# Both small radial layers as four products on parts of the PE array, and the softmax's small products in other banks

### What is the reference?

```python
h = relu(layernorm(x))                       # 12500 x 128
message = (h @ w_src + b_src)[src] + (h @ w_dst)[dst]
r = silu(edge_attr_32 @ fc_w1 + fc_b1)       # 400000 x 32 -> 64
r = silu(r @ fc_w2 + fc_b2)                  # 64 -> 64
r = r @ fc_w3 + fc_b3                        # 64 -> 128
message = message * edge_weight1 * r
message = message @ w_sep + b_sep            # 128 -> 256: 8 heads x (16 alpha + 16 value)
score = einsum(smooth_leaky_relu(alpha), alpha_dot)
att = segment_softmax(score, dst)
out = segment_sum(value * att, dst)
return x + out @ w_proj + b_proj
```

### What was edited?

In `z1` and `z2` the products on zero-padded 128x128 weights become four products each, one for each quarter of the tile's 512 edges, every one on its own rows and columns of the PE array (`tile_position`); their results lie in two banks of z_ps, 128 columns in each. The weights w1 and w2 are stored as 64 columns, once for each row part, without zeros. The bank misc_ps is given up: the softmax's small products go to free columns of rad_ps behind the aggregate's, and the transposes of its weights (`turn_weights`) to free columns of z_ps, in step 10 after the alpha product. PE waits for h1 ahead of the alpha product instead of behind it, for rads ahead of the softmax's products, and in the steps after those for VectorE to have read them. ScalarE copies the turned weights in step 10 instead of step 11.

```diff
         unsorted = sb("unsorted", [1, 1], i32)
-        w1 = sb("w1", [P, 2, P])
-        w2 = sb("w2", [P, P])
+        w1 = sb("w1", [P, FC])
+        w2 = sb("w2", [P, FC])
         w3 = sb("w3", [P, C])
...
-        z_ps = ctx.enter_context(nc.psum_tensor("z_ps", [P, 512], f32))
+        z_ps = ctx.enter_context(nc.psum_tensor("z_ps", [P, 2, 512], f32))
         xT_ps = ctx.enter_context(nc.psum_tensor("xT_ps", [P, 512], f32))
         a_ps = ctx.enter_context(nc.psum_tensor("a_ps", [P, 512], f32))
         v_ps = ctx.enter_context(nc.psum_tensor("v_ps", [P, 512], f32))
         sc_ps = ctx.enter_context(nc.psum_tensor("sc_ps", [P, 512], f32))
-        misc_ps = ctx.enter_context(nc.psum_tensor("misc_ps", [P, 512], f32))
         rad_ps = ctx.enter_context(nc.psum_tensor("rad_ps", [P, 2, 512], f32))
-        PS = [v[:, :] for v in (z_ps, xT_ps, a_ps, v_ps, sc_ps, misc_ps)] + [rad_ps[:, 0], rad_ps[:, 1]]
+        PS = [z_ps[:, 0], z_ps[:, 1], rad_ps[:, 0], rad_ps[:, 1]] + [v[:, :] for v in (xT_ps, a_ps, v_ps, sc_ps)]
...
                     for r in range(2):
-                        loads.append((w1[RAD * (2 * i + r):RAD * (2 * i + r + 1), r, cols], fc_w1))
-                    loads += [(w2[cols, cols], fc_w2), (w3[cols, :], fc_w3),
+                        loads.append((w1[RAD * (2 * i + r):RAD * (2 * i + r + 1), :], fc_w1))
+                    loads += [(w2[cols, :], fc_w2), (w3[cols, :], fc_w3),
                               (b1[cols, :], column(fc_b1)), (b2[cols, :], column(fc_b2))]
...
             KS = 21
+            SPARE = CE + AW
             AHEAD = U - 1
...
                         dve.wait_ge(s_x1, n + 1)
-                        dve.tensor_copy(ends_h[:, :], misc_ps[0:H, 0:2 * G]).then_inc(s_soft, 1)
+                        dve.tensor_copy(ends_h[:, :], rad_ps[0:H, 0, SPARE:SPARE + 2 * G]).then_inc(s_soft, 1)
                         dve.wait_ge(s_soft, k + 7)
...
                         dve.wait_ge(s_x2, n + 1)
-                        dve.tensor_tensor(carried[:, :, :], misc_ps[:, 0:2 * G].rearrange("p (w n) -> p w n", n=G),
+                        dve.tensor_tensor(carried[:, :, :], rad_ps[:, 0, SPARE:SPARE + 2 * G].rearrange("p (w n) -> p w n", n=G),
                                           sel[:, :].unsqueeze(1).broadcast_to((P, 2, G)), ALU.mult).then_inc(s_soft, 1)
...
                         dve.wait_ge(s_fp, n + 1)
-                        dve.tensor_scalar(factor[:, :], misc_ps[:, 0:H], 1.0, None, ALU.add).then_inc(s_soft, 1)
+                        dve.tensor_scalar(factor[:, :], rad_ps[:, 0, SPARE:SPARE + H], 1.0, None, ALU.add).then_inc(s_soft, 1)
...
                     need(act, s_z2, t - 1)
-                    act.activation(h1[:, j % 2], z_ps[:, 0:CE], ACT.Silu, bias=b1[:, :]).then_inc(s_h1, 1)
+                    act.activation(h1[:, j % 2].rearrange("p (i e) -> p i e", i=2), z_ps[:, :, 0:P], ACT.Silu, bias=b1[:, :]).then_inc(s_h1, 1)
                 def second(g, j):
                     t = G * g + j
                     act.wait_ge(s_z2, t + 1)
                     need(act, s_rad, t - 1)
-                    act.activation(h2[:, j % 2], z_ps[:, 0:CE], ACT.Silu, bias=b2[:, :]).then_inc(s_h2, 1)
+                    act.activation(h2[:, j % 2].rearrange("p (r e) -> p r e", r=2), z_ps[:, :, 0:P], ACT.Silu, bias=b2[:, :]).then_inc(s_h2, 1)
...
                 def step(g, j):
                     t = G * g + j
-                    if group(g - 1) and j == 11:
-                        n = g - 1
-                        act.wait_ge(s_wp, n + 1)
-                        need(act, s_wv, G * n)
-                        need(act, s_pc, G * n)
-                        act.activation(wT[:, :, :].rearrange("p s n -> p (s n)"), misc_ps[:, :], ACT.Copy).then_inc(s_wT, 1)
-                        act.wait_ge(s_wT, n + 1)
                     if there(t - LAG + 1):
                         copy_weights(*later(g, j, 1 - LAG))
...
                         if there(t + 1):
                             second(*later(g, j, 1))
+                    if group(g - 1) and j == 10:
+                        n = g - 1
+                        act.wait_ge(s_wp, n + 1)
+                        need(act, s_wv, G * n)
+                        need(act, s_pc, G * n)
+                        act.activation(wT[:, :, :].rearrange("p (b s) n -> p b (s n)", b=2), z_ps[:, :, P:3 * P], ACT.Copy).then_inc(s_wT, 1)
+                        act.wait_ge(s_wT, n + 1)
                     if group(g - 1) and j == 9:
                         n = g - 1
...
                     need(pe, s_h2, t)
-                    for r in range(2):
-                        last = pe.matmul(z_ps[:, r * P:(r + 1) * P], lhsT=w1[:, r], rhs=attr[:, j % U], start=True, stop=True)
+                    for s in range(SUB):
+                        i, r = s // 2, s % 2
+                        rows = slice(RAD * s, RAD * (s + 1))
+                        last = pe.matmul(z_ps[FC * r:FC * (r + 1), i, 0:P], lhsT=w1[rows, :], rhs=attr[rows, j % U], start=True, stop=True,
+                                         tile_position=(RAD * s, FC * r))
                     last.then_inc(s_z1, 1)
                 def z2(g, j):
-                    t = G * g + j
-                    pe.wait_ge(s_h1, t + 1)
-                    pe.matmul(z_ps[:, 0:CE], lhsT=w2[:, :], rhs=h1[:, j % 2], start=True, stop=True).then_inc(s_z2, 1)
+
+                    for s in range(SUB):
+                        i, r = s // 2, s % 2
+                        rows = slice(FC * r, FC * (r + 1))
+                        last = pe.matmul(z_ps[FC * i:FC * (i + 1), r, 0:P], lhsT=w2[rows, :], rhs=h1[rows, j % 2, i * P:(i + 1) * P],
+                                         start=True, stop=True, tile_position=(FC * r, FC * i))
+                    last.then_inc(s_z2, 1)
...
                 def soft(n, j):
+                    need(pe, s_run, 2 * (G * (n + 1) + j - LAG))
                     if j == 5:
                         pe.wait_ge(s_soft, KS * n + 5)
-                        need(pe, s_soft, KS * (n - 1) + KS)
-                        pe.matmul(misc_ps[0:H, 0:2 * G], lhsT=head_of[:, :], rhs=ends[:, :], start=True, stop=True).then_inc(s_x1, 1)
+                        pe.matmul(rad_ps[0:H, 0, SPARE:SPARE + 2 * G], lhsT=head_of[:, :], rhs=ends[:, :], start=True, stop=True).then_inc(s_x1, 1)
                     elif j == 6:
                         pe.wait_ge(s_soft, KS * n + 9)
-                        pe.matmul(misc_ps[:, 0:G], lhsT=head_of_t[:, :], rhs=carry[:, 0:G], start=True, stop=True)
-                        pe.matmul(misc_ps[:, G:2 * G], lhsT=head_of_t[:, :], rhs=carry[:, 19:19 + G], start=True, stop=True).then_inc(s_x2, 1)
-                    elif j == 10:
-                        pe.wait_ge(s_exp, n + 1)
-                        pe.wait_ge(s_soft, KS * n + 12)
-                        for s in range(SUB):
-                            last = pe.transpose(misc_ps[:, s * P:(s + 1) * P], shifted[:, s * P:(s + 1) * P], ident[:, :])
-                        last.then_inc(s_wp, 1)
+                        pe.matmul(rad_ps[:, 0, SPARE:SPARE + G], lhsT=head_of_t[:, :], rhs=carry[:, 0:G], start=True, stop=True)
+                        pe.matmul(rad_ps[:, 0, SPARE + G:SPARE + 2 * G], lhsT=head_of_t[:, :], rhs=carry[:, 19:19 + G], start=True, stop=True).then_inc(s_x2, 1)
                     elif j == 11:
-                        pe.wait_ge(s_wT, n + 1)
                         pe.wait_ge(s_soft, KS * n + 20)
-                        pe.matmul(misc_ps[:, 0:H], lhsT=drop_hot[:, :], rhs=drop_w[:, :], start=True, stop=True).then_inc(s_fp, 1)
+                        pe.matmul(rad_ps[:, 0, SPARE:SPARE + H], lhsT=drop_hot[:, :], rhs=drop_w[:, :], start=True, stop=True).then_inc(s_fp, 1)
+
+                def turn_weights(n):
+                    pe.wait_ge(s_exp, n + 1)
+                    for s in range(SUB):
+                        last = pe.transpose(z_ps[:, s // 2, (1 + s % 2) * P:(2 + s % 2) * P], shifted[:, s * P:(s + 1) * P], ident[:, :])
+                    last.then_inc(s_wp, 1)
                 def step(g, j):
                     t = G * g + j
                     q = j % 2
+                    soft_taken = {5: 7, 6: 12, 11: KS}
                     if there(t):
...
                         if there(t + 1):
+                            if group(g - 1) and j == 11:
+                                pe.wait_ge(s_wT, g)
                             z1(*later(g, j, 1))
+                    if there(t):
+                        pe.wait_ge(s_rads, t + 1)
+                    elif group(g - 1) and j - 1 in soft_taken:
+                        pe.wait_ge(s_soft, KS * (g - 1) + soft_taken[j - 1])
+                    if group(g - 1):
+                        soft(g - 1, j)
                     if there(t - LAG):
-                        if there(t):
-                            pe.wait_ge(s_rads, t + 1)
                         aggregate(*later(g, j, -LAG))
```

(15 more changed lines are left out.)

### Where does the old version spend its time?

How to read it: one execution, slowest core, us unless ns; L and a number is a source line. 1 busy time by engine, 2 the same in 40 slices (tenths; PEclk the granted TensorE clock), 3 DMA queues, 4 the chain that set the end, 5 groups by cost and what they waited for, 6 DMA issues and landing times. The chain is left out here.

```text
span 6818.5 us, 141670 instructions
## 1 busy us (share of the span) xinstructions
PE 5502.6 (81%) x34597; PEld 4072.2 (60%) x34597; DVE 4298.5 (63%) x9063; ACT 2094.3 (31%) x4631; POOL 3787.1 (56%) x3882
## 2 busy tenths in 40 slices
PE   4318888888888888888888888888888888888877
PEld 2105666666666666666666666666666666666663
DVE  6523666666666666666666666666666666666667
ACT  1103333333333333333333333333333333333321
POOL 4435565555556555555556565555555555555524
PEclk7559999999999999999999999999999999999975
DMA  4235555555555555555555555555555555555534
GB/s 132 62 67 144 141 154 144 154 141 142 149 146 154 144 155 142 152 147 151 145 156 148 145 153 143 156 145 155 140 149 142 149 144 149 149 142 155 148 85 114
DMA packets 1088957, 960.44 MB, mean 141 GB/s; under 512 B 201290, under 2 KB 923975, under 8 KB 1088081
## 3 DMA queue, kind: packets, MB, share of 16 engines
q1 hardware_dynamic: 937327, 709.76, 37.4%
q0 software_dynamic: 108784, 223.44, 12.5%
q10 hardware_dynamic: 42290, 22.48, 1.1%
HBM read 809.08 MB, written 149.15 MB: 141 GB/s over the span
## 5 line engine op out<-in xcount | busy, mean ns | idle before, releaser
L1034 POOL DMA_INDIRECT gath<-msg_src,idx x3328 | 3520.7, 1058 | 2579.2 <-PE xT_ps L1320 1043.2
L1280 PE MATMUL rad_ps<-wval,hot 128*128 128x136 f32 x6656 | 1010.8, 297 | 367.8 <-DVE rads L1108 280.7
L1181 ACT ACTIVATE h<-z_ps,b 128x256 f32<-128x256 f32 x832 | 394.7, 474 | 2598.7 <-PE z_ps L1239 1981.7
L1280 PEld LDWEIGHTS rad_ps<-wval,hot 128*128 128x128 f32 x6656 | 876.6, 199 | 461.9 <-issue 457.0
L1336 PE MATMUL a_ps<-msgT,wa 128*128 128x512 f32 x1664 | 927.0, 639 | 277.1 <-DVE msgT L1152 261.5
L1108 DVE SCALAR_TENSOR_TENSOR rads<-rad_ps,b,ea_bc 128x512 f32<-128x512 f32 x832 | 623.7, 750 | 803.2 <-PE rad_ps L1254 441.3
L1152 DVE TENSOR_TENSOR msgT<-xT_ps,rads 128x512 f32<-128x512 f32 x832 | 575.7, 692 | 863.0 <-remote 601.9
L1220 ACT ACTIVATE sil<-a_ps,ba 128x512 f32<-128x512 f32 x832 | 572.5, 688 | 1422.4 <-PE a_ps L1336 677.9
L1341 PEld LDWEIGHTS v_ps<-wv,msgT 128*128 128x128 f32 x6656 | 890.7, 195 | 47.5 <-issue 2.0
L1341 PE MATMUL v_ps<-wv,msgT 128*128 128x128 f32 x6656 | 893.3, 278 | 0.0
L1254 PE MATMUL rad_ps<-h,w 64*128 64x256 f32 x3328 | 605.3, 441 | 271.4 <-ACT h L1187 182.3
(11 more groups left out here) (218 smaller groups left out, 5019.1 us busy)
## 6 DMA issues: line engine op xcount, KB each, us to landing
ea_bc<-ea_rows SPq DMA_DIRECT2D x832, 256.0 KB
win<-msg_dst SPq DMA_DIRECT2D x1664, 96.0 KB
sums<-run SPq DMA_DIRECT2D x832, 136.0 KB
rel_bc<-rel_rows SPq DMA_DIRECT2D x832, 128.0 KB
attr<-in_edge_attr_t SPq DMA_DIRECT2D x1664, 32.0 KB
gath<-msg_src,idx POOLq DMA_INDIRECT x3328
msg_dst<-dst_parts ACTq DMA_DIRECT2D x98, 96.0 KB, 1.6
pen_g<-pen_rows SPq DMA_DIRECT2D x208, 32.1 KB
```

The lines of the kernel that those rows point to most:

```text
L1034: pool.indirect_dma_start(gath[:, u, s], None, msg_src, bass.IndirectOffsetOnAxis(ap=idx[:, j // 8, at:at + 1], axis=0)).then_inc(s_gath[u ...
L1280: last = pe.matmul(rad_ps[:, i, CE:CE + AW], lhsT=hot[:, j % 2, s], rhs=wval[:, j % 2, s].rearrange("p h k -> p (h k)"), start=(r == 0), s ...
```

### How fast was the old version?

| | before |
|---|---|
| median of 3 runs | 6824.73 us |
| profiled execution, own time | 6820.23 us |
| its span | 6818.5 us |
| PE busy (matmul) | 5502.6 us (81%) |
| PE weight loads | 4072.2 us (60%) |
| VectorE busy | 4298.5 us (63%) |
| ScalarE busy | 2094.3 us (31%) |
| GpSimd busy | 3787.1 us (56%) |
| mean granted TensorE clock | 0.926 of full speed |

### What was expected?

PE was taken to bound the edge loop of 832 tiles, with waits in part of each tile. Of at most 0.36 us a tile (300 us), 0.15 us (125 us) was counted, giving 6,700 us, range 6,540 to 6,830.

### Did it help?

The kernel now needs 6.7% more time.

The changed kernel takes 7294.58 us (median; 7251.32 to 7303.31), the kernel before 6825.67 us on the same chips: the ratio is 1.0673 (95% interval 1.0651 to 1.0694). That is 469 us more, where less was predicted, and above the upper end of the range.

The account below looks back on a forecast made before the run.

Parts of the forecast that it names:

- PE sets the pace: Edge loop, first layer: z1 and aggregate fill 0.45 + 1.09 us against msgT's 0.69 us, so z1's saving counts.
- 125 us come back in all: Edge loop, 832 tiles: of at most 0.36 us a tile, 300 us, 0.15 us a tile was counted.
- 0.2 us less per layer: z1 and z2 on PE: each streams 128 columns per part instead of 256, about 0.25 us from start to start.
- the score products: Example for z1 and z2: four products side by side overlap almost fully, eight instructions of 512 columns taking 1.07 us.
- 602 us of waits for "remote": Ahead of msgT in the edge loop: tiles that wait for transfers return nothing of the saving; 602 us waited.
- The rival that I named: z1 and z2: four products do not overlap, costing 1.05 us; 750 us added, about 7,570 us; chance of slower 0.13.
- The moved softmax products and the early wait for h1: Edge loop on PE: the wait is mostly met; the products occur once in 16 tiles and change little.

### Why was the prediction wrong?

**What I said.** PE sets the pace; four products side by side save 0.2 us a layer; 125 us come back in all; the time is 6,700 us. Measured were 7,295 us, 6.7% more than before.

**The main cause.** It is the second layer in four products, which does not shorten PE's work and moves PE's completion signals (the semaphore updates that tell other engines a product is done) in a kernel whose gathers hold them back. With this form alone, the first layer as before and a loop that is not read again, the kernel took 7164.64 us, 5.2% or 350 us more. With two gathers per tile instead of four, half of the source rows left out and PE's products as many, the same form cost 94 us, 1.6%. So some 70% of its cost is not PE's work but comes only with four gathers; that it comes from where the signals fall is read from the traces. The rest of the 6.7% came with the other parts: PE's code read again on top of this form brought the ratio from 1.0517 to 1.0598, and the first layer's form on top of both to 1.0673. No run took that last step apart.

**How the holding works.** Most of PE's signals that fall due from the third gather of a tile until 1.2 us after the start of the fourth (58% just behind the third gather's start, 96% behind the fourth's) arrive together, a median of 1.0 us after the fourth has ended. In the kernel before, PE was ahead: its transposes, first layer and aggregate lay in that stretch, and the transposes' signal came over 0.4 us late in 75% of the tiles. Of such tiles 86% were followed by another, at a median of 6.9 us a tile. That is the gathers' own cycle: 0.8 us from the transposes' signal to the next gather, four gathers in 5.1 us, and 0.8 to 1.2 us until the held signals are released. In the changed kernel the transposes' signal is the late one in 38% of the tiles, only 15% of them are followed by another, and where the order changes from tile to tile, tiles of 5.7 us are followed by tiles of 9.6 us (medians).

What differs ahead of a tile whose transposes' signal is late is its third radial layer. In the kernel before, this layer ended within 0.2 us of the start of the third gather in 43% of the cases, at the edge of the stretch, and its signal was late in 77%. In the three kernels with the second layer in four and four gathers per tile it ended a median of 0.6 to 0.8 us behind that start and was late in 97 to 99%. Then VectorE reads the radial result late (1.4 us late in one tile of the changed kernel), and the aggregate and the alpha product come after it. Over all tiles the third layer's signal is late equally often in both kernels, in 61%, but VectorE's read comes a mean of 1.09 us behind the layer's end instead of 0.84 us, and the second layer's own signal is late in 59% instead of 18%. That the third layer's signal starts the slip is read from these tiles; no run moved it alone.

**The step on "0.2 us less per layer" failed.** The blocks did shrink, from 0.61 and 0.59 us to 0.45 us, as the score products had suggested. But the neighbours grew. From the start of the transposes to the start of the first layer it is 0.53 us where it was 0.44, and from there to the aggregate 0.38 us where it was 0.45 (medians with two gathers per tile): the first layer saved nothing either. With two gathers per tile, where little else waits, the means per tile show it for the second layer, from start to next start: alpha product 0.913 to 0.980 us, second layer 0.438 to 0.380, values 1.008 to 1.127. The sum is 0.13 us longer, not 0.2 shorter; the whole tile is 0.114 us longer, and 832 x 0.114 = 95 us are the 94 measured, in which the moved waits are contained. The Trainium skill, "TensorEngine Tiling (Array Packing)", Key Properties, says that a change of the tiling mode drains the engine; the trace agrees, with some 0.1 us at the changes to and from the small products. I had counted the inside of a block and not its edges; the score products, which served as my example, change shape only once in four tiles.

**The step on who sets the pace failed.** I let "PE sets the pace" rest on one stretch, the aggregate longer than the message multiply. In the tile that starts at 3,502 us of the kernel before, PE ends the aggregate at 3504.27 and then waits 1.24 us for the message multiply; on the page before such waits ahead of the alpha product come to 262 us. With half the gathers the kernel before takes 5783.13 us, ratio 0.8535: four gathers per tile set the pace. I had taken the message multiply's 602 us of waits for "remote" as transfers in some tiles, in which nothing is gained; in that tile it was the transposes' signal, 1.85 us late, and that signal is late in 75% of the tiles. With the first layer alone in four products, whose whole saving I had counted, the ratio was 1.0021 (0.9995 to 1.0048).

**What was not in the sum at all: the size of the loop.** PE ran 1,471 recorded instructions in a pass of the loop before; the moved waits bring that to 1,489, and the four products of both layers, 20 more instructions a tile, to 1,809. Two loops of 1,617 and 1,621 instructions stay on the chip (29 packets of code in all); two of 1,681 are read again in each pass, nine packets of 16 KB, with a branch of 3.6 to 4.2 us instead of 0.2. With the first layer in four products, cutting the second layer's product of 256 columns into two of 128 adds 64 instructions a pass and no streamed column, and the ratio to the kernel before on the same chip went from 1.0021 to 1.0323, 3.0% more. The branches alone took 205 us more. On top of the second layer's form, where tiles are slow already, reading the code again showed less: 1.0598 against 1.0517. The Trainium skill, "Runtime: NRT & Kernel Launch", Instruction fetch mechanics, gives PE a store of 2,048 instructions filled in blocks of 16 KiB and says that a branch out of what is loaded waits for a fetch; the packets and the branch agree, and the limit here lies between 1,621 and 1,681 instructions as the trace records them, below the page's figure.

**The rival that I named.** Four products that do not overlap, 7,570 us, is not what happened: they overlap, in blocks of 0.45 us.

**What held.** The moved softmax products and the early wait for h1 cost nothing with four gathers per tile: without the new forms of the layers the kernel took 6782.31 us, ratio 1.0000 (0.9969 to 1.0032).

### What carries over to other kernels?

Cut the suspected pace-setter in half before you count savings elsewhere: here half the gathers gave 15%, while the first layer's shorter block on the busiest engine gave nothing. Count a product on array parts with the entries into and out of its shape, from its neighbours' starts, not by its own block. And count the instructions of an engine's loop body: 64 more of 1,617 cost 3%, and a count of instruction packets that grows with the passes, or a loop branch of microseconds, shows it.

### What did the runs show that I had not expected?

- GpSimd's gathers hold back PE's completion signals: with four gathers per tile 75% of the transposes' signals were over 0.4 us late, with two none. Signals that wait are then passed on some 60 ns apart. What holds them, the issue of the gathers or their traffic, stays open: the two-gather runs halve both.
- The two losses do not add. Reading the code again cost 3.0% where tiles were fast, 0.8% where the second layer's form had made them slow (the run whose code stays also lacks six waits a tile, and the two intervals touch), and the branch itself took 5.42 us with two gathers per tile and 3.58 us with four.
- Eight more PE instructions a tile, in the first layer's form, left the time where it was (1.0021). Its signal was over 0.4 us late in 74% of the tiles there.
- The mean granted clock went from 0.926 to 0.909 of full speed in the changed kernel. In the record of clock changes, PE spent 631 us of the edge loop at the lower level (1.2 GHz) in the changed kernel and 307 us before; of its 168 falls 38 lie in the first two tiles after the loop's branch, where PE had waited for code. No run took apart what this costs in the changed kernel; with the second layer's form alone and its code not read again the clock was 0.924 and the 5.2% were there.
